# Gathered edges of a graph network: their place in TensorE's order, an earlier rows stage, and edge one-hots made by DVE in each layer

## The chip, the cores and the metric

One Trainium2 chip, one of its cores. The metric is the device time of one launch in microseconds (us). TensorE is PE in the profile (PEld its weight loads), VectorE DVE, ScalarE ACT, GpSimd POOL, SyncE SP.

## What is computed

Seven rounds of message passing over one graph of 6,250 nodes and 100,000 edges: five GRU steps on rows `h @ w`, a decoder with a layer norm, and two mean layers with a second norm.

```python
def step(h, w):
    m = h @ w
    agg = jax.ops.segment_sum(m[src], dst, num_segments=n_nodes)
    gi = agg @ gru_wih.T + gru_bih
    gh = h @ gru_whh.T + gru_bhh
    ...
    return ((1.0 - z) * n + z * h, None)
...
def layer(h, W, b):
    s = jax.ops.segment_sum(h[edge_src], edge_dst, num_segments=n)
    neigh_mean = s / denom
    return jax.nn.relu((h + neigh_mean) @ W + b)
```

What matters here is the `segment_sum`, which every layer does once over all edges.

## The kernel before, in words

The nodes lie in 49 tiles of 128, in 7 strips of 7 tiles. The first 270 us build a matrix of edge counts in HBM. Then come layers 0 to 6, each of which sums the messages in two ways.

- **Dense.** For six units n = 0 to 5 (strips 0, 1, 2, 3, 4 and the first 512 columns of strip 6, the narrow one) PE multiplies the rows of all 49 source tiles with the counts. A unit goes through c = 0 to 6, chunks of 8, 8, 8, 6, 6, 6 and 7 source tiles (`CUTS`); SP loads the counts of each chunk into `ring` when the last reader has left it. These are the matmuls of line 1252 (L1252), of 448 or 512 columns.
- **Gathered.** The other ten target tiles (strip 5 and three tiles of strip 6) are summed edge by edge: 180 gathered chunks of 128 edges in each layer, 18 for a tile. POOL gathers 128 rows of `m_rows` by an indirect DMA into one of 12 slots (L420), and PE multiplies them with the chunk's one-hot of targets (L1325 and L1326, high and low part of the rows). A slot is gathered into again after PE has used it (`edge_used`). POOL starts a layer's gathers when the rows of all strips are in HBM (`rows_out`), and takes them in order.

**Edge one-hots.** `edge_onehot` on DVE (L899) compares the targets of a tile's 18 chunks with 0 to 127: 2,304 elements on 128 partitions, into one of two buffers of `edge_hot`. Before the change that is done ten times, in layer 0; SP stores each in HBM (`hot_keep`, L355) and loads it again in layers 1 to 6 (`hot_load`, L361).

**The order on PE** is written out: for each layer, n and c, `due(n, c)` gives the gathered chunks, in two lists. `before` runs ahead of that (n, c)'s stages and dense matmuls, `after` behind them; the border is where a new target tile begins. Of the earlier strips' results, `PLANS` places stages at an (n, c): `sums` (DVE), `gates0` and `gates1` (18 matmuls each, L1332 to L1334), `rows` (L1358, the rows for the next layer), in the decoder `dec1`, `dec2` (L1381), `x1T` (L1388), in the mean layers `hid` (L1401), `y` (L1408), `mean` (L1418). Strip 6's stages run in unit 0 of the next layer, strip 4's in unit 5. `due` of before is a rule for all layers: a dense tile takes 1.0, a unit 49, the first gather comes at 45, each further one 1.3 later. All engines walk the same (n, c) loop; DVE makes a one-hot, and SP stores or loads one, at the (n, c) at which a tile ends (`tile_ends`).

Of the kernel before, what the change touches and what calls it, by code (L numbers as in the profile page):

```python
# [5 lines left out]
P = 128  # L6
STRIPS = 7
# [43 lines left out]
FIRST_GATHER, GATHER, TILE_TIME, UNIT_TIME = 45.0, 1.3, 1.0, 49.0  # L51
# [17 lines left out]
def at(strip, **chunks):  # L69
# [27 lines left out]
def due(n, c):  # L97
    def until(n, c):
        if (n, c) == (UNITS - 1, STRIPS - 1):
            return GT * NCH  # L100
        tiles = min(2 * CUTS[c + 1], TILES) * (DENSE[n][1] / W)
        when = n * UNIT_TIME + tiles * TILE_TIME
        return max(0, min(GT * NCH, int((when - FIRST_GATHER) / GATHER)))

    low = 0 if (n, c) == (0, 0) else until(n - (c == 0), (c - 1) % STRIPS)
    chunks = list(range(low, until(n, c)))
    cut = next((k for k, i in enumerate(chunks) if i % NCH == 0), len(chunks) if low % NCH else 0)
    return chunks[:cut], chunks[cut:]
# [19 lines left out]
def fast_path(nc, again, pool_dma, x, xT, src, dst, enc_w1T, enc_b1, enc_w2T, enc_b2, conv_w, wihT, whhT, bih, bhh,  # L128
# [12 lines left out]
    hot_d = nc.dram_tensor("edge_hot", (GT, P, NCH * P), u8, kind="Internal").ap()  # L141
# [8 lines left out]
    with ctx:  # L150
# [129 lines left out]
        edge_hot_in = [sem(f"edge_hot_in{i}") for i in range(2)]  # L280
        edge_hot_out = [sem(f"edge_hot_out{i}") for i in range(2)]
        every = [e.num for e in (*s.values(), *a_ready, *kept, *edge_hot_in, *edge_hot_out)]
# [20 lines left out]
        def _(sp):  # L303
# [49 lines left out]
            def hot_keep(j):  # L353
                sp.wait_ge(s["edge_set"], j + 1)
                sp.dma_start(hot_d[j, :, :], edge_hot[:, j % 2, :]).then_inc(edge_hot_out[j % 2], 16)  # L355

            def hot_load(layer, j, of):
                sp.wait_ge(s["edge_used"], of)
                if layer == 1:
                    sp.wait_ge(edge_hot_out[j % 2], 16 * GT // 2)  # L360
# [2308 lines left out]
```

## Time and profile before

| | us |
|---|---|
| median of three runs (2511.83 to 2520.87) | 2513.12 |
| the profiled execution's own time | 2509.22 |
| its span, first to last instruction | 2508.0 |
| PE busy | 2216.9 (88%) |
| POOL busy | 1312.9 (52%) |
| DVE busy | 830.6 (33%) |
| ACT busy | 494.1 (20%) |

The span has 271.7 us ahead of the first dense matmul, seven layers, and 24.3 us from the last mean stage of PE to the end. A busy PE is not PE at its peak, since matmuls overlap; POOL's busy time is descriptor work for the gathers. Times in the rows are from the span's start.

### The profile page before, as it was taken

How to read it: one execution, taken by the hardware profiler on the slowest of the kernel's cores; microseconds unless marked ns; L12 is line 12 of the kernel's file. 1: busy time of each engine (PE TensorE's matmuls, PEld its weight loads, DVE VectorE, ACT ScalarE, POOL GpSimd, SP SyncE). 2: the span in 40 equal slices, each digit the busy share in tenths (PEclk: the TensorE clock that was granted, in tenths of full speed). 3: DMA queues.
4: the chain of work that ended last, by engine and by line, in shares of the span. 5: the costliest groups of instructions: out<-in, count | busy, mean ns of one | idle time of the engine just before them, and what ended most of it. 6: DMA issues, size and time to landing. Idle time of an engine off the chain costs nothing.

```text
span 2508.0 us, 33054 instructions
## 1 busy us (share of the span) xinstructions
PE 2216.9 (88%) x13508; PEld 1374.6 (55%) x13508; DVE 830.6 (33%) x1532; ACT 494.1 (20%) x611; POOL 1312.9 (52%) x1285
## 2 busy tenths in 40 slices
PE   5566899999999999999999999999989999898995
PEld 2455555565565655556556565566654555455452
DVE  5999822242122321223222232233452001102122
ACT  3677311121111211112111121121231000100000
POOL 2000276651677617766167761766533767437773
PEclk8567899999999999999999999999999999999997
DMA  3246455545555455544555445565354555655663
GB/s 116 94 172 205 179 180 153 157 121 169 160 187 158 131 163 168 183 151 121 166 171 188 156 134 161 170 201 180 111 177 137 191 187 179 197 178 194 231 199 79
DMA packets 225645, 410.90 MB, mean 164 GB/s; under 512 B 118911, under 2 KB 159229, under 8 KB 224718
## 3 DMA queue, kind: packets, MB, share of 16 engines
q1 hardware_dynamic: 76294, 276.35, 32.2%
q0 software_dynamic: 41040, 84.20, 12.1%
q10 hardware_dynamic: 108152, 48.16, 7.2%
q8 instruction: 109, 1.79, 0.3%
q14 instruction: 50, 0.41, 0.0%
HBM read 341.15 MB, written 67.44 MB: 163 GB/s over the span
## 4 chain that ended last, share of the span: by engine, by line
PE 67%; DMA 10%; DVE 10%; issue 7%; POOL 5%; ACT 1%; POOLq 0%; ACTq 0%; DVEq 0%
PE banks L1252 45%; DMA scratch<-m_rows,idxT 9%; POOL scratch L420 5%; PE banks L1332 4%; PE banks L1333 3%; PE banks L1334 3%; PE banks L1325 2%; DVE scratch L784 2%; DVE scratch L787 2%; PE banks L1326 2%; PE banks L1358 1%; PE banks L1401 1%; PE banks L1408 1%; DVE scratch L782 1%; PE banks L1244 1%
## 5 line engine op out<-in xcount | busy, mean ns | idle before, releaser
L420 POOL DMA_INDIRECT scratch<-m_rows,idxT x1260 | 1295.4, 1028 | 1061.2 <-issue 329.2
L1252 PE MATMUL banks<-ring,parts 128*128 128x448 fp8e3 (+1 forms) x4312 | 869.4, 361 | 4.3 <-ACT ring L471 1.7
L1252 PE MATMUL banks<-ring,arena 128*128 128x448 fp8e3 (+1 forms) x3234 | 646.6, 359 | 0.0
L1252 PEld LDWEIGHTS banks<-ring,parts 128*128 128x128 f16 x4312 | 421.2, 99 | 407.4 <-issue 40.1
L1252 PEld LDWEIGHTS banks<-ring,arena 128*128 128x128 f16 x3234 | 314.2, 99 | 298.5 <-issue 20.9
L1325 PE MATMUL banks<-scratch 128*128 128x128 fp8e3 x1260 | 182.3, 222 | 120.7 <-DMA scratch<-m_rows,idxT 118.6
L1325 PEld LDWEIGHTS banks<-scratch 128*128 128x128 f16 x1260 | 123.0, 98 | 165.5 <-DMA scratch<-m_rows,idxT 137.3
L1219 PE MATMUL banks<-scratch 128*128 128x125 f16 x1010 | 111.4, 286 | 86.2 <-DVE scratch L787 75.4
L1326 PE MATMUL banks<-scratch 128*128 128x128 fp8e3 x1260 | 182.0, 222 | 0.0
L526 ACT ACTIVATE arena<-banks,c_gate 128x448 f32<-128x448 f32 x70 | 44.3, 633 | 635.2 <-PE banks L1334 635.2
L1012 DVE SCALAR_TENSOR_TENSOR arena<-banks,c_hh,arena 128x448 f32<-128x448 f32 x70 | 47.9, 684 | 346.8 <-ACT arena L526 346.8
L1006 DVE TENSOR_TENSOR parts<-banks,parts 128x896 f16<-128x896 f32 x21 | 22.9, 1092 | 379.7 <-ACT parts L543 379.7
L1219 PEld LDWEIGHTS banks<-scratch 128*128 128x128 f16 x1010 | 89.5, 129 | 106.8 <-DVE scratch L787 96.7
L1326 PEld LDWEIGHTS banks<-scratch 128*128 128x128 f16 x1260 | 124.3, 99 | 22.2
L975 DVE TENSOR_SCALAR gate_in<-banks,undo_b 128x448 fp32r<-128x448 f32 (+1 forms) x60 | 39.0, 650 | 245.4 <-PE banks L1252 245.0
L1332 PE MATMUL banks<-gate_in,w_hh 128*128 128x448 f32 x210 | 87.2, 415 | 12.3 <-DVE arena L1014 11.3
L467 ACT ACTIVATE ring<-banks 128x1250 int16<-128x1250 f32 (+1 forms) x54 | 83.1, 1567 | 21.6 <-PE banks L1219 19.5
L1332 PE MATMUL banks<-gate_in,w_ih 128*128 128x448 f32 x210 | 78.2, 372 | 7.2 <-DVE gate_in L974 7.2
L522 ACT ACTIVATE scratch<-banks,undo_b 128x128 f32<-128x128 f32 x60 | 22.0, 367 | 316.9 <-PE banks L1326 313.7
L784 DVE TENSOR_TENSOR scratch<-scratch,iota_h 128x1280 f16<-128x1280 f16 x101 | 82.8, 820 | 0.0
L787 DVE TENSOR_TENSOR scratch<-scratch 128x1250 f16<-128x1250 f16 x101 | 81.2, 804 | 0.0
L1333 PE MATMUL banks<-gate_in,w_hh 128*128 128x448 f32 x210 | 80.4, 383 | 0.0
(220 smaller groups left out, 1825.8 us busy)
## 6 DMA issues: line engine op xcount, KB each, us to landing
ring<-pair_counts SPq DMA_DIRECT2D x136, 896.0 KB, 4.6
ring<-pair_counts SPq DMA_DIRECT2D x102, 672.0 KB, 4.5
scratch<-m_rows,idxT POOLq DMA_INDIRECT x1260
scratch<-edge_hot SPq DMA_DIRECT2D x60, 288.0 KB
pair_counts<-ring SPq DMA_DIRECT2D x3, 5600.0 KB, 16.7
ring<-pair_counts SPq DMA_DIRECT2D x28, 512.0 KB, 4.1
m_rows<-parts ACTq DMA_DIRECT2D x56, 224.0 KB
pair_counts<-arena SPq DMA_DIRECT2D x2, 5600.0 KB, 16.8
```

The source lines that it names most:

```text
L420: pool.indirect_dma_start(edge_rows[:, n % SLOTS, :], None, rows_d[layer % 2], bass.IndirectOffsetOnAxis(ap=idxT[:, i:i + 1], axis=0), bou ...
L467: last = act.activation(to, of, ACT.Copy)
L784: dve.tensor_tensor(hot_lo[:, n % 2, :, :, :], couples(loT, c, BW).unsqueeze(2).broadcast_to((P, HB, P, 2)), iota_h[:, :, :].unsqueeze(1). ...
L787: dve.tensor_tensor(hot_mv[:, n % 2, :, :, :, :], hot_q[:, n % 2, :, :, :].unsqueeze(3).broadcast_to((P, HB, PAIRS, WIN, 2)), hot_rel[:, m ...
L1012: my.did(dve.scalar_tensor_tensor(half(t_g, b), psG[:, 3, 0:H], c_hh[:, 2:3], half(r_g, b), ALU.add, ALU.mult))
L1219: last = pe.matmul(banks[:, 3 * (n % 2) + w // 4, (w % 4) * P:(w % 4) * P + PAIRS * WIN], hot_lo[:, n % 2, w // 2, :, w % 2], hot_mv[:, n ...
L1252: return pe.matmul(psA[:, b, 0:width], m_rows[layer % 2][:, part, t * P:(t + 1) * P], pair[:, b * H:b * H + width, r], start=t == part == ...
L1325: pe.matmul(edge_ps, edge_rows[:, slot, 0:F], marks, start=k == 0, stop=False, skip_group_check=True)
L1326: pe.matmul(edge_ps, edge_rows[:, slot, F:2 * F], marks, start=False, stop=k == NCH - 1, skip_group_check=True).then_inc(s["edge_used"], 1)
L1332: pe.matmul(psG[:, bank, 0:H], w_high, half(low, b), start=start, stop=False)
L1333: pe.matmul(psG[:, bank, 0:H], w_low, half(high, b), start=False, stop=False)
L1334: return pe.matmul(psG[:, bank, 0:H], w_high, half(high, b), start=False, stop=stop)
```

## The change

`due` takes the layer, and comes from `gather_plan(layer)`, which plays PE's and POOL's clocks with constants for each stage, the dense tiles, the gathers and their landing, and gives each (n, c) the chunks that have landed by the end of its dense matmuls; what is left comes at the last (n, c). The split into `before` and `after` is as it was. Strip 6's `rows` goes from c = 4 to c = 1, its `dec1`, `dec2`, `x1T` from 2, 3, 5 to 1, 2, 4, its `y` from 4 to 2, its `mean` from 2 to 1; strip 4's `rows` from 5 to 4, its `y` from 4 to 3. DVE makes 70 one-hots in place of 10, and the 10 stores and 60 loads on SP's queue go, with their semaphores.

```diff
-FIRST_GATHER, GATHER, TILE_TIME, UNIT_TIME = 45.0, 1.3, 1.0, 49.0
...
-                     5: at(4, sums=0, gates0=0, gates1=1, rows=5), 0: at(6, sums=0, gates0=0, gates1=0, rows=4)})
+                     5: at(4, sums=0, gates0=0, gates1=1, rows=4), 0: at(6, sums=0, gates0=0, gates1=0, rows=1)})
...
-                        0: at(6, sums=0, gates0=0, gates1=0, dec1=2, dec2=3, x1T=5)})
+                        0: at(6, sums=0, gates0=0, gates1=0, dec1=1, dec2=2, x1T=4)})
...
+def gather_plan(layer):
+    rows_at, delay = {"gru": ("rows", 8.0), "decode": ("dec2", 20.0), "mean1": ("y", 10.0)}.get(KINDS[layer - 1] if layer else "", ("", 0.0))
+    clock, begun, issued, used, plan = 0.0, 0.0 if layer == 0 else None, [], [], {}
+    for n in range(UNITS):
+        for c in range(STRIPS):
+            for stage, _, _ in stages(layer, n, c):
+                clock += STAGE_US.get(stage, 0.0)
+                if n == 0 and stage == rows_at:
+                    begun = clock + delay
+            clock += DENSE_US * (min(2 * CUTS[c + 1], TILES) - 2 * CUTS[c]) * DENSE[n][1] / W
+            chunks = []
+            while begun is not None and len(used) < GT * NCH:
+                i = len(used)
+                when = max(begun, issued[-1] + GATHER_US if issued else 0.0, used[i - SLOTS] if i >= SLOTS else 0.0)
+                if when + LANDING_US > clock and (n, c) != (UNITS - 1, STRIPS - 1):
+                    break
+                issued.append(when)
+                chunks.append(i)
+                clock = max(clock, when + LANDING_US) + EDGE_US
+                used.append(clock)
+            cut = next((k for k, i in enumerate(chunks) if i % NCH == 0), len(chunks))
+            plan[n, c] = chunks[:cut], chunks[cut:]
+    return plan
...
+DENSE_US, GATHER_US, LANDING_US, EDGE_US = 0.765, 1.31, 3.0, 0.115
...
-            def hot_keep(j):
...
-            def hot_load(layer, j, of):
...
-            def edge_onehot(j):
-                if j >= 2:
-                    dve.wait_ge(s["edge_used"], (j - 1) * NCH)
-                    dve.wait_ge(edge_hot_out[j % 2], 16 * (j // 2))
+            def edge_onehot(made):
+                j = made % GT
+                if made >= 2:
+                    dve.wait_ge(s["edge_used"], (made - 1) * NCH)
...
-                            if layer == 0 and j + 2 < GT:
-                                edge_onehot(j + 2)
+                            if layer * GT + j + 2 < 7 * GT:
+                                edge_onehot(layer * GT + j + 2)
...
-                    if layer == 0:
-                        pe.wait_ge(s["edge_set"], j + 1)
-                    else:
-                        pe.wait_ge(edge_hot_in[j % 2], 16 * ((layer - 1) * GT // 2 + j // 2 + 1))
+                    pe.wait_ge(s["edge_set"], layer * GT + j + 1)
```

How many of a layer's 180 gathered chunks stand in units 0 to 5: before, in every layer, 3, 37, 38, 38, 37, 27; now 29, 39, 39, 40, 33, 0 in layer 0; 18, 39, 39, 39, 45, 0 in layers 1 to 3; 18, 41, 42, 42, 37, 0 in layer 4; 4, 37, 37, 37, 43, 22 in layer 5; 11, 33, 32, 33, 35, 36 in layer 6, whose last 18 stand behind all dense matmuls.

First place, PE from the end of strip 6's gates, at the start of layer 1, to the first gathered chunk (L1252 is L1251 now, L1358 is L1354, L1325 is L1321, L1334 is L1330). Before, and now:

```order
L1334 MATMUL banks<-gate_in,w_ih 128x448
L1252 MATMUL banks<-ring,arena 128x448 x120
L1358 MATMUL banks<-w_convs,arena 128x128 x7
L1252 MATMUL banks<-ring,arena 128x448 x76
L1325 MATMUL banks<-scratch 128x128
```

```order
L1330 MATMUL banks<-gate_in,w_ih 128x448
L1251 MATMUL banks<-ring,arena 128x448 x32
L1354 MATMUL banks<-w_convs,arena 128x128 x7
L1251 MATMUL banks<-ring,arena 128x448 x64
L1321 MATMUL banks<-scratch 128x128
```

The rows of strip 6 stand 88 dense matmuls earlier, and the first chunk 100 earlier.

Second place, PE around strip 4's rows in unit 5 of layer 0, as before and as now:

```order
L1325 MATMUL banks<-scratch 128x128
L1326 MATMUL banks<-scratch 128x128
L1358 MATMUL banks<-w_convs,arena 128x128 x7
L1252 MATMUL banks<-ring,parts 128x512 x12
L1325 MATMUL banks<-scratch 128x128
```

```order
L1330 MATMUL banks<-gate_in,w_ih 128x448
L1251 MATMUL banks<-ring,parts 128x512 x44
L1354 MATMUL banks<-w_convs,arena 128x128 x7
L1251 MATMUL banks<-ring,parts 128x512 x38
L1328 MATMUL banks<-gate_in,w_hh 128x448
```

No gathered chunk is left between the dense matmuls of unit 5; next come the gates of strip 6.

Third place, DVE in layer 1, from the end of a strip's second gates to the next strip's sums; before, and now:

```order
L1027 TENSOR_TENSOR arena<-arena 128x448
L1000 TENSOR_TENSOR gate_in<-hT,gate_in 128x896
L1006 TENSOR_TENSOR arena<-banks,arena 128x896
L904 MEMSET banks 128x384
L975 TENSOR_SCALAR gate_in<-banks,undo_b 128x448
```

```order
L1026 TENSOR_TENSOR arena<-arena 128x448
L999 TENSOR_TENSOR gate_in<-hT,gate_in 128x896
L898 TENSOR_TENSOR scratch<-dstT,iota_h 128x2304
L1005 TENSOR_TENSOR parts<-banks,parts 128x896
L903 MEMSET banks 128x384
L898 TENSOR_TENSOR scratch<-dstT,iota_h 128x2304
L974 TENSOR_SCALAR gate_in<-banks,undo_b 128x448
```

Two one-hots (L898) stand there that were none of DVE's work in this layer.

## Rows read from the trace of the kernel before

**Rows 1.** Windows by layer, 0 to 6: stretch, length, busy PE, PEld, DVE, ACT, POOL; clock.
```profile
271.73:587.61 315.88, 294.84 (x1738) 179.36 (x1739) 118.17 (x157) 43.38 (x66) 193.37 (x182) 0.96 0.55 174
587.61:901.68 314.07, 295.91 (x1790) 184.39 (x1789) 80.62 (x126) 47.85 (x73) 183.25 (x180) 0.98 0.52 160
901.68:1219.20 317.52, 299.24 (x1789) 186.84 (x1788) 80.19 (x121) 47.85 (x73) 182.65 (x180) 0.97 0.51 158
1219.20:1529.67 310.47, 295.12 (x1791) 184.01 (x1789) 80.17 (x121) 47.86 (x73) 182.63 (x180) 0.99 0.52 162
1529.67:1871.97 342.30, 317.72 (x1898) 201.90 (x1897) 122.95 (x278) 77.03 (x103) 185.71 (x180) 0.98 0.53 164
1871.97:2186.78 314.81, 287.28 (x1711) 166.47 (x1710) 49.01 (x79) 31.20 (x44) 182.83 (x180) 0.95 0.57 178
2186.78:2483.74 296.96, 264.46 (x1574) 144.78 (x1573) 62.26 (x175) 13.02 (x27) 184.74 (x180) 0.95 0.58 187
```
**Rows 2.** Waits of the whole span: who waited for whom, us in total, times, longest.
```profile
PE banks L1325 <- DMA scratch<-m_rows,idxT: 118.6, 92, 4.2
```
**Rows 3.** Timeline of PE, start of layer 1: start, us, what, [idle before].
```profile
597.57 22.87 PE L1252 MATMUL banks<-ring,arena 128*128 128x448 fp8e3 x120
620.28 1.73 PE L1358 MATMUL banks<-w_convs,arena 128*128 128x128 f32 x14
...
636.27 0.22 PE L1326 MATMUL banks<-scratch 128*128 128x128 fp8e3 x1
...
636.72 0.22 PE L1326 MATMUL banks<-scratch 128*128 128x128 fp8e3 x1
638.74 0.23 PE L1325 MATMUL banks<-scratch 128*128 128x128 fp8e3 x1 [1.80 <-DMA scratch<-m_rows,idxT]
...
642.24 0.29 PE L1325 MATMUL banks<-scratch 128*128 128x128 fp8e3 x1 [3.22 <-DMA scratch<-m_rows,idxT]
```
**Rows 4.** Timeline of POOL: the first gathers of layers 1, 5 and 6.
```profile
628.34 1.03 POOL L420 DMA_INDIRECT scratch<-m_rows,idxT  x1 [51.07 <-DMA m_rows<-arena]
...
632.28 1.00 POOL L420 DMA_INDIRECT scratch<-m_rows,idxT  x1 [0.30 <-issue]
...
1919.18 0.99 POOL L420 DMA_INDIRECT scratch<-m_rows,idxT  x1 [62.24 <-DMA m_rows<-arena]
...
2228.09 0.99 POOL L420 DMA_INDIRECT scratch<-m_rows,idxT  x1 [48.85 <-DMA m_rows<-parts]
```
**Rows 5.** Groups of POOL in layer 1: count, busy us, mean ns, idle before by releaser.
```profile
L420 POOL DMA_INDIRECT scratch<-m_rows,idxT x180 | 183.3, 1018 | 130.6 <-DMA m_rows<-arena 51.1 <-issue 45.1 <-PE banks L1326 34.4
```
**Rows 6.** Timeline, layer 0: two one-hots, and gathers that met one.
```profile
332.56 2.56 DVE L899 TENSOR_TENSOR scratch<-dstT,iota_h 128x2304 uint8<-128x2304 f16 x1 [0.71 <-PE banks L1326]
333.07 2.92 POOL L420 DMA_INDIRECT scratch<-m_rows,idxT  x1 [2.01 <-PE banks L1326]
...
508.02 2.12 POOL L420 DMA_INDIRECT scratch<-m_rows,idxT  x1 [5.37 <-PE banks L1326]
...
537.74 1.16 POOL L420 DMA_INDIRECT scratch<-m_rows,idxT  x1 [3.77 <-PE banks L1326]
...
537.94 2.55 DVE L899 TENSOR_TENSOR scratch<-dstT,iota_h 128x2304 uint8<-128x2304 f16 x1
```
**Rows 7.** Timeline of PE: stages in layers 0, 1 and 4, and layer 6's last dense matmuls.
```profile
528.45 0.45 PE L1332 MATMUL banks<-gate_in,w_hh 128*128 128x448 f32 x1
...
856.83 1.78 PE L1358 MATMUL banks<-w_convs,arena 128*128 128x128 f32 x14
...
1791.41 3.32 PE L1388 MATMUL banks<-ident,arena 128*128 128x128 f32 x14 [3.25 <-DVEq L1090]
...
2476.24 5.36 PE L1252 MATMUL banks<-ring,parts 128*128 128x512 fp8e3 x14
```
**Rows 8.** Groups of PE, unit 5 of layer 1 (856.8 to 901.7).
```profile
L1325 PE MATMUL banks<-scratch 128*128 128x128 fp8e3 x29 | 4.4, 223 | 2.9 <-DMA scratch<-m_rows,idxT 2.8
```
**Rows 9.** Page, part 6: DMA issues, the loads of one-hots.
```profile
scratch<-edge_hot SPq DMA_DIRECT2D x60, 288.0 KB
```

More of the change, by code:

```diff
@@ L94, in stages @@
     return [(stage, of, strip) for when, stage, strip in PLANS[KINDS[of]][n] if when == c]
[L97 to L108, printed above, removed]
@@ L113, in tile_ends, with due @@
+STAGE_US = {"gates0": 3.7, "gates1": 3.7, "rows": 1.8, "dec1": 1.6, "dec2": 1.8, "x1T": 1.8, "hid": 3.2, "y": 3.6, "mean": 1.8}
+DENSE_US, GATHER_US, LANDING_US, EDGE_US = 0.765, 1.31, 3.0, 0.115
+GATHERS = [gather_plan(layer) for layer in range(7)]
+def due(layer, n, c):
+    return GATHERS[layer][n, c]
+def tile_ends(layer, n, c):
+    before, after = due(layer, n, c)
     return [i // NCH for i in before + after if i % NCH == NCH - 1]
@@ L279, in fast_path @@
         kept = [sem(f"strip_kept{i}") for i in range(2)]
-        edge_hot_in = [sem(f"edge_hot_in{i}") for i in range(2)]
-        edge_hot_out = [sem(f"edge_hot_out{i}") for i in range(2)]
-        every = [e.num for e in (*s.values(), *a_ready, *kept, *edge_hot_in, *edge_hot_out)]
+        every = [e.num for e in (*s.values(), *a_ready, *kept)]
         used = range(min(every), max(every) + 1)
@@ L374, in _ @@
                             load(layer + (n + 1) // UNITS, (n + 1) % UNITS, c)
-                        for j in tile_ends(n, c):
-                            if layer == 0 and j + 1 < GT:
-                                hot_keep(j + 1)
-                            to, tile = divmod(layer * GT + j + 2, GT)
-                            if 0 < to < 7:
-                                hot_load(to, tile, (layer * GT + j + 1) * NCH)
         @block.gpsimd
@@ L515, in tiles_out @@
             def tiles_out(layer, n, c):
-                for j in tile_ends(n, c):
+                for j in tile_ends(layer, n, c):
                     act.wait_ge(s["edge_used"], (layer * GT + j + 1) * NCH)
@@ L1160, in _ @@
                             kinds[of](of, strip, stage)
-                        for j in tile_ends(n, c):
-                            if layer == 0 and j + 2 < GT:
-                                edge_onehot(j + 2)
+                        for j in (tile_ends(layer, n, c) if layer < 7 else ()):
+                            if layer * GT + j + 2 < 7 * GT:
+                                edge_onehot(layer * GT + j + 2)
                 if layer == 1:
@@ L1305, in wait_edges_read @@
             def wait_edges_read(layer, n, c):
-                ended = sum(len(tile_ends(a, b)) for a in range(UNITS) for b in range(STRIPS) if (a, b) <= (n, c))
-                tiles = min(layer * GT + ended, 7 * GT)
+                ended = [len(tile_ends(layer, a, b)) for a in range(UNITS) for b in range(STRIPS) if (a, b) <= (n, c)] if layer < 7 else []
+                tiles = layer * GT + sum(ended)
                 if tiles:
@@ L1425, in _ @@
                     for c in range(STRIPS):
-                        before, after = due(n, c) if layer < 7 else ((), ())
+                        before, after = due(layer, n, c) if layer < 7 else ((), ())
                         for i in before:
```

14 lines of the change are left out of this document (2 added, 12 removed).

## The prediction

> **What bounds the kernel now.** I read the windows by layer first, then who waits for whom, then the timelines of PE, POOL and DVE in single layers. The seven layers take 2212 of 2508 us, and PE is busy in 89 to 95% of each [rows 1]: the bound is PE, and POOL is busy in little more than half. What PE loses to gathers is 118.6 us in 92 waits [rows 2], some 17 per layer. The change can win that at most, and what the halved clock after a stall costs; the granted clock is 0.95 to 0.99 in the layers [rows 1]. The reader should see that POOL is not idle for lack of work: between layers it has none (51.1 us in layer 1), and within one it waits 34.4 us for PE to free a slot [rows 5]. Its own pace is one gather in 1.31 us (632.28 less 628.34, over 3) [rows 4], so 180 take at least 234 us of a layer of 314. The new order decides by which of the two is late.
>
> **Earlier rows of strip 6.** In layer 1, PE does 120 dense matmuls in 22.71 us, 0.189 each, then the rows at 620.28 [rows 3]; the first gather starts at 628.34, 8.06 later [rows 4]. With 88 dense matmuls fewer ahead, both come 16.65 us earlier: the first gather 24.1 us from the layer's start (587.61) [rows 1], in place of 40.7. The gates' results must be ready behind 32 dense matmuls (6.06 us). They now have 22.7 us; the chain is five short operations, and I price this at 0, or 2 us per layer if they are late. In the decoder the stage moves by 24 matmuls, 4.5 us; in layer 5, `y` moves by 56, 10.6 us.
>
> **The new places of the chunks.** In layers 0 to 4 none is left in unit 5. So the end of a layer is: last gather lands, then a fixed rest of PE. And the planner compares a gather's landing with the end of the dense matmuls of an (n, c), while `before`, most of the chunks, runs ahead of that (n, c)'s stages and dense matmuls. With gates and 32 dense matmuls that is some 10 us sooner than planned. PE must wait there once, and is then 10 us behind the plan, with fewer slots to spare for POOL. That is the step on which my sign rests: the gathers become the bound of these layers.
>
> The path of a GRU layer (1 to 3), term by term:
> - start to first gather: 24.1.
> - 180 gathers: 234.0, and 3.8 for those that took longer than 1.00 (183.3 less 179.5) [rows 5]: 237.8.
> - one-hots, next part: 14.4.
> - waits of POOL for a slot: now 34.4 [rows 5]. In unit 4 the two gates with their dense matmuls, 2 x 9.8 us, have one chunk between them, while 12 slots last 15.7 us: at least 4. Most of today's waits come from chunks placed long after their landing, and these go. I take 12, nearer the low end; the bounds are 4 and 34.
> - landing: gather 6 of layer 1, issued at 634.9, lets PE go on at 638.74, gather 7 at 642.24 [rows 3], 3.9 and 6.1 after issue. Of this 1.3 is in the gathers' term; I take 2.6.
> - the rest of PE, from strip 5's rows (856.83) [rows 7] to the layer's end (901.68) [rows 1]: 44.85, less 27 chunks of 0.11 (0.45 for four) [rows 3] and 2.9 of stall [rows 8]: 39.0.
>
> Sum 329.9, against 314.07, 317.52 and 310.47 [rows 1], mean 314.0: +15.9 each, +48.
>
> Layer 4 begins alike, and its chunks end ahead of `x1T` of strip 3 (1791.41) [rows 7]; from there to 1871.97 are 80.6 us, less 25 chunks not hidden in the decoder's own waits, 77.8. With 180 gathers at 240.2 (185.71 busy) [rows 1] and 8 for slots: 24.1 + 240.2 + 14.4 + 8 + 2.6 + 77.8 = 367.1, +25. Layer 0 starts its gathers 0.9 ahead of its dense matmuls; 237.8 + 16 (ten one-hots) + 12 + 2.6, and from the gates of 528.45 [rows 7] to 587.61 59.2 less 37 chunks and about 3 of stall, 52: 319.5, +4. Layer 5: first gather 47.2 from its start (1919.18 less 1871.97) [rows 1, 4], now 42.7; + 237.8 + 14.4 + 6 + 2.6 + 3 for the last dense chunk = 306.5, -8. Layer 6: first gather 41.3 after its start [rows 1, 4], now 30.7; + 239.2 + 12.8 + 2 + 2.6 + 1 = 288.3. Its last chunks stand behind the dense matmuls, so that those of 2476.24 [rows 7] no longer follow them: -9.
>
> Together 48 + 25 + 4 - 8 - 9 = **+60 us**.
>
> **One-hots on DVE.** 60 more of 2.56 us [rows 6] are 154 us on an engine busy for a third: DVE itself has room. Each waits on DVE for PE to end a tile; queued behind it are the next sums and gates, and ACT and PE wait for those. But dense matmuls follow the tile's last chunk on PE, 4.5 us or more, and cover the 2.56; so sums and gates wait rarely; I take 0, and up to 20 us if one in three holds a chain by 1 us. What they cost is POOL's time. A gather that begins while a one-hot runs ends only after it: 2.92 us in place of 1.00, with its end 0.87 behind the one-hot's (335.99 and 335.12) [rows 6]. Eight one-hots stand alone in layer 0; six met such a gather, from 2.92 down to 2.12 us, mean 2.60, so +1.60. One gather had begun 0.20 ahead of the one-hot and took 1.16, and one one-hot met none. With POOL seldom idle, nine in a layer meet one: 9 x 1.60 = 14.4. The low bound is the mean over all eight, 1.22 each (11.0); the high one the whole 2.56 (23.0).
>
> The Trainium skill ("SBUF — State Buffer", Who interferes with whom) has it that a DVE instruction with two SBUF inputs contends with a GpSimd instruction that reads SBUF, and not with one that only writes it. If a gather counted as one that only writes descriptors, the one-hots would cost nothing and the sum would be that of the third rival; the rows above contradict this here. The same page (SBUF: two separate sides) calls the shared ports a lock for the whole instruction; the price by it is the high bound.
>
> **SP's queue** loses 10 stores and 60 loads of 288 KB [rows 9]. No wait for them is among PE's, and the ring loads stand ahead of them in each (n, c): 0, or up to 10 us gained through gathers that land sooner. The stores of the rows, on ACT's queue, move with the rows, past nothing that is waited for. Strip 4's rows one chunk earlier: 0, nothing waits there.
>
> The sum against the profiled execution, 2509.2: 2569. The median of the runs is 4 above it, so I say 2573.
>
> **Rivals.**
> 1. *POOL pays the full length of each one-hot.* 61 hits x 0.96 more = 59: 2632. For it: POOL is never idle in the new order. Against: none of the eight shows over 1.93.
> 2. *The gathers bound the layers, but slots hardly wait:* 1.22 per one-hot and 4 fewer us of slot waits in each of layers 0 to 4: 61 x 0.38 + 20 = 43 less, about 2530; with slot waits at 4 in all of them 2515. No change, more or less.
> 3. *Faster: POOL does not become the bound.* It decides when a layer's gathers take under 248 us (314 less 24.1, 2.6 and 39.0) from first to last. If one-hots fall in POOL's pauses (14.4 off each layer) and slot waits are halved (6 each): GRU layers -4.5 each, layer 4 +7, layer 0 -18, layers 5 and 6 -26 and -23: -74, so 2439. For it: the rows come 16.65 us earlier, and 118.6 us of stalls are there to be won. Against: the chunks of `before`, run ahead of the time for which they were planned.
> 4. That the change does not do what it says: the order of rows and one-hots on the engines excludes it.
>
> **Chances.** Forecast 0.50, rival 1 0.15, rival 2 0.14, rival 3 0.21. A measurement of this kernel tells 0.5%, 12.6 us, from no change. Rival 3 is faster, most of rival 2 is the middle: faster 0.20, same 0.11, slower 0.69. The range leaves out the outer half of rival 3 and the end of rival 1: 2465 to 2645.
>
> **What would show it.** Right: the first gather of layer 1 some 24 us after its start; 70 L898 on DVE, most with a gather of 2 to 3 us beside them; POOL's 180 gathers over 255 us or more in layers 1 to 4; GRU layers of 325 to 335, waits of L1321 for gathers above 150 us in total, none in unit 5; layers 5 and 6 shorter. Wrong: if GRU layers come under 314, if the gathers' stretch is under 248, or if PE waits for DVE (one-hots ahead of sums and gates) by more than 20 us in total.

## The result, and the profile after

The changed kernel takes 2611.1 us (median of 4 runs, 2609.6 to 2612.9); beside it on the same chip the kernel before took 2517.0. The ratio is 1.0373, with a 95% interval of 1.0344 to 1.0403: slower by 94 us, where +60 was forecast. The profiled executions have spans of 2610.8 and 2508.0, 102.8 apart; the one of before lay at the low end of its runs.

The windows by layer, 0 to 6, of the changed kernel (columns as in [rows 1]):

```profile
275.32:598.35 323.03, 296.18 (x1738) 182.76 (x1739) 123.06 (x159) 43.38 (x66) 197.80 (x182) 0.94 0.50 159
598.35:934.64 336.29, 306.76 (x1790) 193.30 (x1789) 105.42 (x136) 47.73 (x73) 196.82 (x180) 0.95 0.46 140
934.64:1272.26 337.62, 307.57 (x1791) 193.94 (x1789) 104.94 (x131) 47.74 (x73) 196.36 (x180) 0.94 0.46 140
1272.26:1610.23 337.97, 307.99 (x1790) 193.94 (x1789) 104.94 (x131) 47.75 (x73) 197.71 (x180) 0.94 0.46 140
1610.23:1987.76 377.53, 334.32 (x1898) 211.85 (x1897) 147.86 (x288) 76.90 (x103) 196.46 (x180) 0.93 0.47 142
1987.76:2297.55 309.79, 286.87 (x1710) 168.86 (x1709) 72.01 (x88) 31.20 (x44) 195.60 (x180) 0.96 0.54 168
...
2297.55:2587.75 290.20, 257.12 (x1575) 143.93 (x1573) 85.18 (x184) 12.91 (x27) 200.08 (x180) 0.95 0.58 186
```

Against [rows 1], layer by layer: +7.2, +22.2, +20.1, +27.5, +35.2, -5.0, -6.8. POOL's 180 gathers take 13 to 15 us more in layers 1, 2, 3, 5 and 6, and 11 more in layer 4. PE does the same matmuls in 8 to 17 us more busy time in layers 1 to 4, at a lower granted clock.

Who waits for whom, over the whole span (us, times, longest), in the changed kernel:

```profile
DVE scratch L898 <- PE banks L1322: 313.4, 37, 31.8
...
PE banks L1321 <- DMA scratch<-m_rows,idxT: 176.5, 109, 4.2
...
POOL scratch L419 <- PE banks L1322: 129.0, 144, 7.9
```

PE's waits for gathers are up from 118.6 [rows 2]. DVE waits long for PE before its one-hots, which shows only that it had nothing else to do.

Layer 1 by its path. The first gather, in POOL's timeline, and POOL's group of the layer:

```profile
622.41 1.03 POOL L419 DMA_INDIRECT scratch<-m_rows,idxT  x1 [85.60 <-DMA m_rows<-arena]
```

```profile
L419 POOL DMA_INDIRECT scratch<-m_rows,idxT x180 | 196.8, 1093 | 158.9 <-DMA m_rows<-arena 85.6 <-issue 47.8 <-PE banks L1322 25.4
```

And PE at the end of its gathered chunks:

```profile
897.17 0.23 PE L1321 MATMUL banks<-scratch 128*128 128x128 fp8e3 x1 [0.40 <-DMA scratch<-m_rows,idxT]
...
897.91 1.83 PE L1354 MATMUL banks<-w_convs,arena 128*128 128x128 f32 x14 [0.46 <-ACT scratch L521]
```

The first gather comes 24.06 after the layer's start, the last one ends at 892.49, 270.08 later; PE is at strip 5's rows 5.42 after that, and at the layer's end 36.73 later. Together 336.29. POOL is idle 158.9 us in the group, of which 85.6 lie ahead of the first gather. The other 73.3 are 179 gaps of 0.30 (53.7) and 19.6 of real waits. On the same measure the kernel before had 25.8 in layer 1: 79.5 idle behind the first gather [rows 5], less 53.7. The gathers are one chain from 622 to 892, and PE follows it.

### The profile page after: what moved, and what is told of

It is laid out like the page before. It is cut to its first block, busy times and chain, and to the rows that moved or that the text cites. A ratio compares the mean times of both kernels' runs of the same rounds, so it can differ in the third digit from the quotient of the medians.

```text
span 2610.8 us, 33016 instructions
## 1 busy us (share of the span) xinstructions
PE 2261.4 (87%) x13508; PEld 1417.5 (54%) x13508; DVE 980.2 (38%) x1592; ACT 493.8 (19%) x611; POOL 1399.0 (54%) x1285
## 3 DMA queue, kind: packets, MB, share of 16 engines
q0 software_dynamic: 41040, 84.20, 11.5%
q8 instruction: 108, 1.77, 0.3%
## 4 chain that ended last, share of the span: by engine, by line
PE 66%; DMA 10%; DVE 9%; issue 7%; POOL 5%; ACT 1%; POOLq 0%; ACTq 0%; DVEq 0%
PE banks L1251 44%; DMA scratch<-m_rows,idxT 9%; POOL scratch L419 5%; PE banks L1328 4%; PE banks L1329 4%; PE banks L1330 4%; PE banks L1321 2%; DVE scratch L783 2%; DVE scratch L786 2%; PE banks L1322 2%; PE banks L1354 2%; PE banks L1404 1%; PE banks L1397 1%; PE banks L1243 1%; DVE scratch L781 1%
## 5 line engine op out<-in xcount | busy, mean ns | idle before, releaser
L419 POOL DMA_INDIRECT scratch<-m_rows,idxT x1260 | 1381.0, 1096 | 1082.9 <-issue 340.5
L1251 PE MATMUL banks<-ring,parts 128*128 128x448 fp8e3 (+1 forms) x4312 | 863.9, 359 | 2.8 <-ACT ring L470 1.7
L1251 PE MATMUL banks<-ring,arena 128*128 128x448 fp8e3 (+1 forms) x3234 | 642.9, 357 | 0.0
L1251 PEld LDWEIGHTS banks<-ring,parts 128*128 128x128 f16 x4312 | 419.8, 99 | 400.4 <-issue 30.4
L1251 PEld LDWEIGHTS banks<-ring,arena 128*128 128x128 f16 x3234 | 313.7, 98 | 295.4 <-issue 15.2
L1321 PE MATMUL banks<-scratch 128*128 128x128 fp8e3 x1260 | 183.8, 223 | 178.7 <-DMA scratch<-m_rows,idxT 176.5
L898 DVE TENSOR_TENSOR scratch<-dstT,iota_h 128x2304 uint8<-128x2304 f16 x70 | 178.7, 2554 | 314.7 <-PE banks L1322 313.4
L1321 PEld LDWEIGHTS banks<-scratch 128*128 128x128 f16 x1260 | 123.4, 98 | 224.1 <-DMA scratch<-m_rows,idxT 196.8
L1218 PEld LDWEIGHTS banks<-scratch 128*128 128x128 f16 x1010 | 90.2, 130 | 107.1 <-DVE scratch L786 96.1
L1328 PE MATMUL banks<-gate_in,w_hh 128*128 128x448 f32 x210 | 100.2, 477 | 12.6 <-DVE arena L1013 11.3
L1330 PE MATMUL banks<-gate_in,w_hh 128*128 128x448 f32 x210 | 91.6, 436 | 0.0
L1329 PE MATMUL banks<-gate_in,w_hh 128*128 128x448 f32 x210 | 91.5, 435 | 0.0
## 6 DMA issues: line engine op xcount, KB each, us to landing
pair_counts<-ring SPq DMA_DIRECT2D x3, 5600.0 KB, 16.5
```

The costliest lines, as they stand in the source:

```text
L419: pool.indirect_dma_start(edge_rows[:, n % SLOTS, :], None, rows_d[layer % 2], bass.IndirectOffsetOnAxis(ap=idxT[:, i:i + 1], axis=0), bou ...
L898: dve.tensor_tensor(edge_hot[:, j % 2, :].rearrange("p (k d) -> p k d", d=P), dstT[:, j * NCH:(j + 1) * NCH].unsqueeze(2).broadcast_to((P, ...
L1218: last = pe.matmul(banks[:, 3 * (n % 2) + w // 4, (w % 4) * P:(w % 4) * P + PAIRS * WIN], hot_lo[:, n % 2, w // 2, :, w % 2], hot_mv[:, n ...
L1251: return pe.matmul(psA[:, b, 0:width], m_rows[layer % 2][:, part, t * P:(t + 1) * P], pair[:, b * H:b * H + width, r], start=t == part == ...
L1321: pe.matmul(edge_ps, edge_rows[:, slot, 0:F], marks, start=k == 0, stop=False, skip_group_check=True)
L1328: pe.matmul(psG[:, bank, 0:H], w_high, half(low, b), start=start, stop=False)
```

## Experiments

Each ran 5 or 6 times beside the kernel before, whose median was 2521 to 2523 in these comparisons (the changed kernel's was with 2517). PE's waits are those for gathers over the whole span; the two columns of POOL are for layer 1, gathers busy, and first start to last end.

| kernel | median | ratio, 95% | PE waits | POOL busy | stretch |
|---|---|---|---|---|---|
| changed | 2611.1 | 1.0373 (1.0344 to 1.0403) | 176.5 | 196.8 | 270.1 |
| e_order_stored | 2561.1 | 1.0146 (1.0123 to 1.0169) | 150.3 | 181.5 | 255.4 |
| e_hots_only | 2567.9 | 1.0177 (1.0153 to 1.0201) | 144.9 | 194.8 | 274.8 |
| e_rows_only | 2499.7 | 0.9900 (0.9882 to 0.9918) | 107.5 | 181.6 | 275.1 |
| e_one_source | 2552.7 | 1.0123 (1.0102 to 1.0143) | 144.4 | 182.9 | 257.9 |
| e_slots20 | 2541.4 | 1.0070 (1.0048 to 1.0092) | 136.1 | 195.5 | 250.0 |
| e_rows_one | 2489.6 | 0.9863 (0.9837 to 0.9888) | 96.1 | 183.0 | 271.9 |
| e_planfix | 2505.0 | 0.9926 (0.9902 to 0.9950) | 111.1 | 197.1 | 253.3 |
| e_planfix_l3 | 2424.2 | 0.9603 (0.9581 to 0.9626) | 54.5 | 183.6 | 239.2 |
| e_planfix_stored | 2425.0 | 0.9617 (0.9594 to 0.9640) | 49.3 | 180.2 | 261.7 |
| e_planfix_one | 2417.0 | 0.9579 (0.9556 to 0.9603) | 43.7 | 183.4 | 260.5 |
| e_planfix_s20 | 2399.8 | 0.9511 (0.9487 to 0.9534) | 32.7 | 183.9 | 238.5 |

### The change taken apart

**The order without the one-hots.** The changed kernel with the semaphores, stores and loads of before:

```diff
+            def hot_keep(j):
...
+            def hot_load(layer, j, of):
...
-                            if layer * GT + j + 2 < 7 * GT:
-                                edge_onehot(layer * GT + j + 2)
+                            if layer == 0 and j + 2 < GT:
+                                edge_onehot(j + 2)
```

> The changed kernel's order of rows and chunks, but with the one-hots made ten times in layer 0, stored, and loaded again in layers 1 to 6, as before the change. Theory A (the gathers bound layers 1 to 4, so what a one-hot takes from POOL is on the path): the 13.5 us of POOL per layer go from six layers, 81 us, and a few of PE's waits with them; about 2525 us, 2505 to 2550, and POOL's gathers of a layer in 250 to 258 us in place of 270. Theory B (the one-hots fall into pauses that POOL would have anyway, and the new places of the chunks cost everything): 2590 or more. Theory C (the new order by itself is a gain, the one-hots are the whole loss): under 2500.

Measured: 2561.1, which is +1.46%, 37 us on 2520. That lies between theory A's range, which ended at 2550, and theory B's 2590. The stretch of layer 1 is 255.4, as theory A had it, but the gain on the changed kernel is 50 us by the medians (57 by the ratios), not 81. Its windows of layers 1 to 4:

```profile
600.89:923.93 323.04, 300.25 (x1791) 188.49 (x1789) 80.62 (x126) 47.77 (x73) 181.52 (x180) 0.97 0.52 155
923.93:1251.11 327.18, 302.78 (x1790) 190.57 (x1789) 80.28 (x121) 47.77 (x73) 181.33 (x180) 0.96 0.51 153
1251.11:1578.55 327.44, 303.53 (x1790) 191.13 (x1789) 80.30 (x121) 47.78 (x73) 181.21 (x180) 0.95 0.51 153
1578.55:1949.09 370.54, 329.37 (x1898) 207.96 (x1897) 122.78 (x278) 76.94 (x103) 184.49 (x180) 0.94 0.50 153
```

The one-hots cost 13.3, 10.4, 10.5 and 7.0 us in these layers, and 12.3 in layers 5 and 6 together (from layer 5's start to the end 623.0 against 610.7). POOL's gathers were busy 15.3, 15.0, 16.5, 12.0 and 24.6 us longer: what the one-hots take goes onto the path almost whole in layer 1, by two thirds in 2 to 4, and by half in 5 and 6. The order by itself costs 10.5 in layer 0 (274.51 to 600.89, 326.4) and 9.0, 9.7, 17.0 and 28.2 in layers 1 to 4 against [rows 1], and gives back 25.3 from layer 5 to the end. It is not a gain that one-hots ate up: theory C falls, and B as well; of theory A the mechanism stays, and its size was too large.

**The one-hots without the order.** The kernel before with `edge_onehot` in all layers and no stores or loads:

```diff
-                            if layer == 0 and j + 2 < GT:
-                                edge_onehot(j + 2)
+                            if layer * GT + j + 2 < 7 * GT:
+                                edge_onehot(layer * GT + j + 2)
```

> The kernel before, its order untouched, with DVE making the one-hots in all seven layers, and no stores and loads of them. Theory A (a one-hot takes 1.2 to 1.6 us from POOL, and POOL has 34 us of waits for slots in a layer into which part of it goes): 60 one-hots cost between 10 and 75 us, about 2560. Theory B (POOL's waits hide them all, as the order leaves POOL room): 2510 to 2525. Theory D (one-hots stand on DVE ahead of sums and gates, PE waits for DVE): slower as well, but with waits of PE for DVE up by over 20 us.

Measured: +1.77%, 45 us, inside theory A. PE's waits for DVE at the gates are 11.3 us here as before, so theory D falls. In layer 1 POOL's slot pauses did not swallow the one-hots, though the group of the layer has as much of them as [rows 5]:

```profile
L400 POOL DMA_INDIRECT scratch<-m_rows,idxT x180 | 194.8, 1082 | 133.1 <-DMA m_rows<-arena 53.0 <-issue 46.0 <-PE banks L1303 34.0
```

The pauses for slots still total 34.0, and 11.5 us of gathering came on top of them; the window of the layer is 328.13 for 314.07. In layer 5 they did swallow them. Its group, in the kernel before and in this one:

```profile
L420 POOL DMA_INDIRECT scratch<-m_rows,idxT x180 | 182.8, 1016 | 139.5 <-DMA m_rows<-arena 62.2 <-issue 48.4 <-PE banks L1326 28.8
L400 POOL DMA_INDIRECT scratch<-m_rows,idxT x180 | 195.0, 1083 | 126.5 <-DMA m_rows<-arena 61.5 <-issue 48.4 <-PE banks L1303 16.5
```

POOL is busy 12.2 us longer, its pauses for slots are 12.3 shorter, and the layer takes 315.0 (1919.50 to 2234.50) in place of 314.81 [rows 1]. The two halves, 37 and 45, sum to 82, and the whole change is 94.

**Only the earlier rows.** The kernel before with the changed `PLANS` and nothing else of the change:

```diff
-                     5: at(4, sums=0, gates0=0, gates1=1, rows=5), 0: at(6, sums=0, gates0=0, gates1=0, rows=4)})
+                     5: at(4, sums=0, gates0=0, gates1=1, rows=4), 0: at(6, sums=0, gates0=0, gates1=0, rows=1)})
```

> The kernel before with the earlier places of strip 6's and strip 4's stages alone; the chunks where they were, the one-hots stored and loaded. The rows of strip 6 come 16 us sooner and the chunks stay, so that slots fill ahead of their use: PE's 118.6 us of waits for gathers go down to 70 to 90, and the time to about 2485, 2470 to 2500. If the earlier rows themselves cost something (gates late, PE waiting for DVE or ACT), it is 2515 or more.

Measured: -1.0%, 25 us, so their price was rightly 0. PE's waits went to 107.5 and not to 70 to 90, and the GRU layers are what they were (313.91, 317.33 and 311.92 us against [rows 1]). The gathers start sooner, POOL then waits for chunks that stand where they stood, and the layer ends with the same last chunk. Between the profiled executions, whose spans are only 9.2 apart, it gains in layer 4 (3.4) and from layer 5 to the end (622.1 against 636.0), and is 7.0 later at layer 1's start, of which 4.6 lie ahead of layer 0; I did not follow that. In layers 1 to 3 earlier data were worth nothing to a written order that does not use them sooner.

### Why a one-hot costs POOL anything

DVE and POOL in layer 1 of the changed kernel, timeline:

```profile
707.88 1.00 POOL L419 DMA_INDIRECT scratch<-m_rows,idxT  x1 [0.30 <-issue]
708.64 2.56 DVE L898 TENSOR_TENSOR scratch<-dstT,iota_h 128x2304 uint8<-128x2304 f16 x1 [7.17 <-PE banks L1322]
709.19 2.88 POOL L419 DMA_INDIRECT scratch<-m_rows,idxT  x1 [0.30 <-issue]
```

The gather begins at 709.19 and ends at 712.07, 0.87 behind the one-hot's end (711.20), as in [rows 6]. Beside nine of layer 1's ten one-hots a gather begins, and these nine take 2.11 to 3.32 us, together 14.4 more than nine of 1.00, or 1.60 each; POOL's busy time of the layer rises by 13.5 (196.8 less 183.3). The next edit changes three things of the one-hots at once: one tensor input in place of two, 18 short operations in place of a long one, and the targets (`dstT`) in 32 bits:

```diff
-        idxT, dstT = sb("idxT", [P, GT * NCH], i32), sb("dstT", [P, GT * NCH], f16)
+        idxT, dstT = sb("idxT", [P, GT * NCH], i32), sb("dstT", [P, GT * NCH])
...
-                dve.tensor_tensor(edge_hot[:, j % 2, :].rearrange("p (k d) -> p k d", d=P),
-                                  dstT[:, j * NCH:(j + 1) * NCH].unsqueeze(2).broadcast_to((P, NCH, P)),
-                                  iota_h[:, :, 0].unsqueeze(1).broadcast_to((P, NCH, P)), ALU.is_equal).then_inc(s["edge_set"], 1)
+                for k in range(NCH):
+                    last = dve.tensor_scalar(edge_hot[:, j % 2, k * P:(k + 1) * P], iota_h[:, :, 0],
+                                             dstT[:, j * NCH + k:j * NCH + k + 1], None, ALU.is_equal)
+                last.then_inc(s["edge_set"], 1)
```

> The changed kernel with each one-hot made by 18 operations on DVE of 128x128, each with one tensor and one value per partition for its inputs, in place of one of 128x2304 with two tensors for inputs. If POOL is held by the whole of a two-input operation, gathers beside one-hots are back at about 1.0 to 1.2 us, POOL's busy time of layer 1 at 183 to 186 in place of 196.8, and the time near that of the changed order with stored one-hots, 2520 to 2560. If POOL is held by any work of DVE on these buffers, or each of the 18 holds it anew, POOL's busy time stays at 197 or more and the time at 2600 or more. Should DVE take over 4 us for the 18, PE may wait for one-hots instead, and would show it at L1321 for DVE.

Measured: 2552.7, the first of the three outcomes. The same place of the timeline, with the short one-hots:

```profile
698.28 1.00 POOL L419 DMA_INDIRECT scratch<-m_rows,idxT  x1 [0.30 <-issue]
699.06 3.68 DVE L899 TENSOR_SCALAR scratch<-iota_h,dstT 128x128 uint8<-128x128 f16 x18 [7.18 <-PE banks L1323]
699.58 1.02 POOL L419 DMA_INDIRECT scratch<-m_rows,idxT  x1 [0.30 <-issue]
700.91 1.07 POOL L419 DMA_INDIRECT scratch<-m_rows,idxT  x1 [0.30 <-issue]
702.28 1.00 POOL L419 DMA_INDIRECT scratch<-m_rows,idxT  x1 [0.30 <-issue]
```

DVE works 3.68 us for a tile's one-hots in place of 2.56, and gathers beside it take 1.00 to 1.07 in place of 2.88. So it is not DVE's presence that held POOL. But the time alone does not say whether the one input or the short operations freed it. Other operations of DVE beside gathers, in the same trace, tell more. First two that have one input each:

```profile
283.24 1.49 DVE L924 TENSOR_REDUCE arena<-arena 126x10 f32<-126x1280 f16 x1
283.63 0.99 POOL L419 DMA_INDIRECT scratch<-m_rows,idxT  x1 [0.30 <-PE banks L1323]
284.76 0.49 DVE L922 TENSOR_SCALAR arena<-mid 126x1280 f16<-126x1280 f16 x1
284.93 1.19 POOL L419 DMA_INDIRECT scratch<-m_rows,idxT  x1 [0.30 <-issue]
```

Two inputs, of which one is `banks` (PSUM), and two inputs in SBUF:

```profile
690.25 1.09 DVE L1006 TENSOR_TENSOR parts<-banks,parts 128x896 f16<-128x896 f32 x1 [10.88 <-ACT parts L542]
690.47 1.00 POOL L419 DMA_INDIRECT scratch<-m_rows,idxT  x1 [0.30 <-issue]
...
1775.16 1.07 DVE L1000 TENSOR_TENSOR gate_in<-hT,gate_in 128x896 fp32r<-128x896 f32 x1
1775.35 1.75 POOL L419 DMA_INDIRECT scratch<-m_rows,idxT  x1 [0.31 <-issue]
```

The reduction and the operation that reads `banks` leave the gather at 0.99 and 1.00. The one with both inputs in SBUF holds it until 0.87 behind its own end (1777.10 and 1776.23), and so does the `TENSOR_SCALAR` of 16-bit elements, L922, though it has one input (286.12 and 285.25). The new one-hots are such a `TENSOR_SCALAR`, and they hold POOL too. These two of the 18 stand where the gather of 700.91 began:

```profile
700.63 0.48 DVE L899 TENSOR_SCALAR scratch<-iota_h,dstT 128x128 uint8<-128x128 f16 x2
```

The second ends at 701.11, and the gather at 701.98, 0.87 later. Of the operation that it met, 0.20 us were left, and it took 1.07. So what `e_one_source` gains is by these rows the shortness of each operation, some 0.2 to 0.3 us: a gather waits for the one that it meets and not for the rest of the 18. (They do hold it anew, which I had put with the second outcome, but too shortly to show in the time.) L922 has one input and holds a gather, so that one input would not have been enough. No run makes the one-hots by 18 short operations with two inputs.

The Trainium skill ("SBUF — State Buffer", Who interferes with whom) states that a DVE instruction with two SBUF inputs contends with a GpSimd instruction that reads SBUF, and that one with at most one SBUF input, outside the 2-port perf modes, does not contend with GpSimd. The trace agrees where a gather stood at 2.88 and 1.75 us beside the former, and at 0.99 beside the reduction; that a gather reads SBUF in the sense of that rule is what 2.88 suggests. Whether the `TENSOR_SCALAR` that held gathers ran in a 2-port mode, no view here shows.

### Why the order costs anything

PE and POOL in layer 1 of the changed kernel, where the first gates of unit 1 and 32 dense matmuls stand ahead of 16 chunks (8 of `after`, then 8 of `before` of the next (n, c)):

```profile
658.62 6.23 PE L1251 MATMUL banks<-ring,arena 128*128 128x448 fp8e3 x32
...
661.46 1.00 POOL L419 DMA_INDIRECT scratch<-m_rows,idxT  x1 [0.30 <-issue]
664.68 0.22 PE L1321 MATMUL banks<-scratch 128*128 128x128 fp8e3 x1
...
665.73 0.99 POOL L419 DMA_INDIRECT scratch<-m_rows,idxT  x1 [3.26 <-PE banks L1322]
...
669.59 0.23 PE L1321 MATMUL banks<-scratch 128*128 128x128 fp8e3 x1 [3.41 <-DMA scratch<-m_rows,idxT]
...
672.39 0.72 PE L1328 MATMUL banks<-gate_in,w_hh 128*128 128x448 f32 x1
672.91 0.57 PE L1329 MATMUL banks<-gate_in,w_hh 128*128 128x448 f32 x1
673.28 0.57 PE L1330 MATMUL banks<-gate_in,w_hh 128*128 128x448 f32 x1
```

At 662.46 all 12 slots are full, and POOL stops for 3.26 us. PE takes the 12 in 1.5 us, then idles 3.41 for the gather that POOL could not issue, though dense matmuls were at hand, written behind the chunks. PE and POOL wait for each other in turn. Then the second gates run at 0.37 to 0.38 us each from start to start, not at 0.20 as the first ones did ahead of the stall (657.82, 658.02, 658.22); windows of the changed kernel ahead of the stall, in it and behind it:

```profile
640.00:664.00 24.00, 24.00 (x140) 14.36 (x139) 8.48 (x10) 2.19 (x4) 17.58 (x17) 1.00 0.54 173
664.70:672.30 7.60, 2.29 (x32) 1.72 (x31) 0.00 (x0) 0.00 (x0) 5.05 (x6) 0.95 0.46 155
672.39:676.40 4.01, 4.01 (x13) 3.59 (x12) 0.00 (x0) 0.00 (x0) 3.10 (x4) 0.50 0.18 53
```

The granted clock is 0.50 (1.2 of 2.4 GHz) for the 4 us behind a stretch in which PE was busy for 2.29 of 7.60 us, so a stall is paid a second time as busy time.

Two edits try the two sides of this. More slots, in the same order:

```diff
-SLOTS = 12
+SLOTS = 20
+PLAN_SLOTS = 12
...
-                when = max(begun, issued[-1] + GATHER_US if issued else 0.0, used[i - SLOTS] if i >= SLOTS else 0.0)
+                when = max(begun, issued[-1] + GATHER_US if issued else 0.0, used[i - PLAN_SLOTS] if i >= PLAN_SLOTS else 0.0)
```

> The changed kernel with 20 slots for gathers in place of 12, and the order of all instructions as it is (the plan is still made with 12). In layers 1 to 3 of the changed kernel 180 gathers take 270.1 us: 196.8 busy, 179 gaps of 0.30, and about 20 of waits for PE to free a slot. Theory A (those waits are on the path of each of layers 0 to 4): POOL's gathers come down to 250 to 260 us a layer and the time by 20 to 98 us, to 2513 to 2590. Rival (PE is late for another reason, POOL only follows): POOL's stretch shrinks, the layers do not, and the time is 2600 or more.

Measured: 2541.4, 70 us (by the ratios 76) under the changed kernel, inside theory A. Its group of POOL in layer 1:

```profile
L420 POOL DMA_INDIRECT scratch<-m_rows,idxT x180 | 195.5, 1086 | 139.0 <-DMA m_rows<-arena 84.4 <-issue 47.2 <-PE banks L1323 7.3
```

Idle behind the first gather is 54.6, which is 179 x 0.30 and 0.9 more: the 19.6 us of waits have gone, the stretch is 250.0, and the layer 320.03 (16.3 less).

And the place of the chunks. The planner's list `before` now takes what has landed when the (n, c) begins, and `after`, where a tile is complete, what has landed at its end (`take` does both):

```diff
+            take(before, False, True)
             for stage, _, _ in stages(layer, n, c):
                 clock += STAGE_US.get(stage, 0.0)
...
             clock += DENSE_US * (min(2 * CUTS[c + 1], TILES) - 2 * CUTS[c]) * DENSE[n][1] / W
-            chunks = []
...
+            if len(used) % NCH == 0 or (n, c) == (UNITS - 1, STRIPS - 1):
+                take(after, (n, c) == (UNITS - 1, STRIPS - 1), False)
```

> The changed kernel with a planner that gives the chunks of `before` only where they have landed at the start of their (n, c), and those of `after` where they have landed at its end; its constants, the rows' places and DVE's one-hots are the same. Some (n, c) then have no chunk and others 15 to 20. Theory A (chunks put ahead of stages and dense matmuls by which they were to have landed stall PE, and with it the slots): PE's waits for gathers go from 176.5 to 130 or less and the time to 2500 to 2560, although each one-hot still takes its 1.2 to 1.6 us from POOL. Rival (the places within an (n, c) do not matter, since POOL is the bound either way): 2595 to 2620. Long rows of chunks may empty the slots faster than POOL fills them; then the waits stay and are only elsewhere.

Measured: 2505.0, 106 us (by the ratios 113) under the changed kernel and inside theory A, with the same rows, slots and long one-hots. PE's waits are 111.1, the stretch of layer 1 253.3. The rival falls: the places of the chunks do matter, and with other ones the new order is 0.7% faster than the kernel before although the one-hots still hold POOL (197.1 us busy). The edit moves chunks between (n, c)s and units as well as within them: units 0 to 5 of layers 1 to 3 now hold 13, 39, 44, 34, 44 and 6.

### Both causes removed

The same planner with the 18 short operations of `e_one_source` and 5.0 us for a landing (`HOT_US`, a term for one-hots, is 0 in all these plans):

```diff
-DENSE_US, GATHER_US, LANDING_US, EDGE_US = 0.765, 1.31, 3.0, 0.115
+DENSE_US, GATHER_US, LANDING_US, EDGE_US, HOT_US = 0.765, 1.31, 5.0, 0.115, 0.0
```

> The same planner, with 5.0 us for a gather's landing in place of 3.0, and the one-hots made by 18 operations with one tensor input each. If the two causes are the two above and independent, the 58 us that the one-input form gave in the changed kernel come off this as well, and the longer landing takes some more waits: 2440 to 2490, faster than both kernels. If the changed rows and chunks lose for a reason that is in neither, it is above 2510.

Measured: 2417.0, 4.2% faster than the kernel before, and 23 us below the expected range. The waits of the whole span and the window of layer 1:

```profile
POOL scratch L427 <- PE banks L1331: 187.4, 153, 7.9
...
PE banks L1330 <- DMA scratch<-m_rows,idxT: 43.7, 41, 2.9
```

```profile
570.85:872.90 302.05, 293.35 (x1791) 183.95 (x1789) 116.77 (x306) 47.75 (x73) 183.44 (x180) 0.99 0.53 157
```

PE is busy 293.35 of 302.05 us at a granted clock of 0.99, and POOL waits for PE: PE is the bound again. Which of the two edits gave it (`LANDING_US` back to 3.0, the order of `e_planfix`):

> The planner that gives chunks landed at the start of an (n, c) (2505.0 with 3.0 us for a landing and two-input one-hots; 2417.0 with 5.0 us and one-input one-hots), now with 3.0 us and one-input one-hots: it tells apart what of those 88 us is the one-hots' form. If it is the form as in the changed kernel (58 us there), 2440 to 2455, and the longer landing gave the other 25 to 35; if the landing gave next to nothing, 2415 to 2425; if it gave most, above 2470.

Measured: 2424.2, in the range for a landing that gave next to nothing. The short operations gave 81 us on `e_planfix`, more than in the changed kernel, and the longer landing 7 (the intervals overlap), not the 25 to 35 that I expected. So the price of the long one-hots is not a constant: 58 us in the one order (63 by the ratios), 81 in the other. The stored one-hots of `e_order_stored` under this planner, with 5.0:

> The same planner with 5.0 us for a landing and 12 slots, one-hots made in layer 0 alone, stored and loaded again. In the changed kernel's order the stored form took 2561.1 and the one-input form 2552.7. If the loads of 288 KB cost the same here, 2420 to 2430; if they are hidden where PE is the bound, 2410 to 2420.

Measured: 2425.0, in the first range, 8 us above the short form, with intervals that overlap. The same small difference shows twice more (2561.1 against 2552.7, 2499.7 against 2489.6). It is not the price of the 10 stores and 60 loads of 288 KB alone, for the stored form also makes its ten one-hots of layer 0 by long operations. In those two pairs layer 0 takes 326.4 against 313.0 us, and 318.4 against 305.3: more than the whole difference lies there. What the stores and loads cost is not shown.

Then `e_planfix_one` with more slots:

```diff
-SLOTS = 12
+SLOTS = 20
```

> The fastest version so far (that planner, 5.0 us, one-input one-hots, 2417.0) with 20 slots, known to the planner too. POOL waits 187.4 us for slots there, and PE 43.7 us for gathers. If the slots still set when PE's chunks land, the 43.7 us go down by half and the time to 2385 to 2405. If PE is the bound and POOL's waits for slots are only what it has left over, 2410 to 2425.

Measured: 2399.8, in the first range, though PE's waits went from 43.7 to 32.7 and not by half. It is the fastest version, 4.9% faster than the kernel before (0.9487 to 0.9534).

**DVE's order.** `e_rows_only` with the edits of `e_hots_only` and of `e_one_source`:

```diff
-                            if layer == 0 and j + 2 < GT:
-                                edge_onehot(j + 2)
+                            if layer * GT + j + 2 < 7 * GT:
+                                edge_onehot(layer * GT + j + 2)
```

> The kernel before with the earlier rows stages (alone they gave 2499.7) and with one-hots in each layer made by 18 operations with one tensor input each, its places of the chunks untouched. If one-input one-hots cost POOL nothing and the stores and loads of 288 KB cost a little, it is 2485 to 2500. If DVE's 3.6 us for a one-hot now hold sums and gates back (DVE's order), it is 2510 or more.

Measured: 2489.6. One-hots of 3.6 us on DVE ahead of sums and gates hold nothing back, as the first range had it: PE's waits for DVE at the gates are 11.3 us, as before.

## Why the prediction was right, and where it was not

**The step on which the sign rested held.** `before` runs ahead of the time for which its chunks were planned; the stall at 669.59 is that step in the trace, and `e_planfix`, which changes the chunks' places alone, turns +3.7% into -0.7%. The gathers became the bound of layers 1 to 4. The first gather came at 24.06 (24.1 was forecast). Of L1321 there is no wait in unit 5 of layers 0 to 4, which has none of it, and layers 5 and 6 are shorter. GRU layers came at 336 to 338, above the 325 to 335 that I named.

**The path of a GRU layer, term by term** (layer 1): gathers without one-hots and slot waits 237.0 (183.3 and 53.7) for 237.8; one-hots 13.5 for 14.4 (14.4 by the nine gathers themselves); **slot waits 19.6 for 12**; **from the last gather's end to PE's rows 5.4, where I had 2.6**; the rest 36.7 for 39.0; sum 336.3 for 329.9. The mis-sized term is the slot waits. The 34.4 of [rows 5], from which I took them, holds the 0.30 that lies ahead of every gather; beyond these it was 25.8, and 19.6 is to be held against that. I took a value near the low end, since most of today's waits come from late chunks and those would go. They did, and others came: the largest are like that at 665.73, 16 chunks in a row against 12 slots, and `e_slots20` shows what they were worth. Layers 2 and 3 have the same parts, and their gates of strip 6 take 11.5 us, not 10.0, at the lower clock.

**Layer 4** was +35 for +25: slot waits 14.3 (264.46 less 196.46 and 53.7) for 8; and from the last gather's end to the layer's end 87.4 us, where 80.4 were forecast. I have no experiment on the latter. **Layer 0** was +7 for +4, **5 and 6** -5 and -7 for -8 and -9. Of the 102.8 between the profiled spans, 3.6 lie ahead of the layers, in work that the change does not touch.

**The halved clock** had no term. In layer 1 PE was busy 10.9 us more for the same 1790 matmuls [rows 1], at a granted clock of 0.95 in place of 0.98. In a layer bound by gathers part of this is hidden beside them; the runs do not say how much.

**The split between the causes was wrong,** though the sum was near. By my terms the 60 one-hots were 85 us of the path (five times 14.4, and 12.8), and the new order a gain of 25. Taken alone, the order cost 37, and the one-hots 45 in the order of before and 57 in the new one. So the order was put 62 us too low and the one-hots 28 too high beside it; that the two errors cancel in part is luck. By my own sum it was the one-hots that made the forecast slower, and the sign of the order by itself was wrong. The order's failure was in the slot waits and the clock, above: in `e_order_stored` the real slot waits are 20.2, 22.3, 23.1 and 20.7 in layers 1 to 4, where I had 12, 12, 12 and 8. For the one-hots, the price per hit was right (1.60, nine in layer 1); so was their sum on POOL (83 us for 85, over layers 1 to 6, against the stored form); what failed was to put all of it on the path, where 53 arrived.

**The rivals.** The full length of a one-hot (rival 1): no, 1.60 per hit, and 2632 was above the measurement. (Its 61 hits should be 63 by my own terms, 2 us more.) Slots hardly wait (rival 2): no, 19.6. POOL does not become the bound (rival 3): no in this order, since the stretch is 270 and not under 248. But its claim that there was time to win is what `e_planfix_one` shows. Where the prediction equates free one-hots with this rival's sum, it is short of a step: without the 85 us the forecast would be a gain of 25, and the rival also halves the slot waits. Queued work behind one-hots on DVE: PE's waits in the layers for DVE are as before, 11.3 at the gates in both kernels. The earlier rows at 0: held. SP's queue at 0 to 10 gained: not shown, since the pairs differ in layer 0's one-hots too.

## What to carry to other kernels

A written order that interleaves a slow producer with other work must use each result where it is ready at that point of the order, not at the end of the step that holds it: chunks that were planned for the end of a step and written ahead of it cost more than the earlier start gave (37 us slower with the stored one-hots). When a plan comes out wrong, look for two engines that wait in turn with the ring full on one side and the consumer behind it on the other; more slots and a different place each cure it, and each shows its size. And where a gather engine has no slack, look at how long each single vector operation beside it holds it, not at their sum: 18 short operations of 3.7 us together were cheaper than one of 2.6.

## What the runs showed of the hardware that I had not expected

- An operation of DVE holds an indirect gather of POOL that begins beside it until 0.87 us behind its own end when both its inputs are in SBUF (2.88 us beside a one-hot of 2.56, up to 3.32; 1.75 beside one of 1.07), and also when it is a `TENSOR_SCALAR` of 16-bit elements with one input (1.19 beside one of 0.49). A `TENSOR_REDUCE` of 1.49 us with one input (0.99) and an operation of 1.09 us that reads PSUM and SBUF (1.00) do not.
- 18 operations of 0.2 to 0.3 us that hold gathers in this way, 3.68 us together, leave the gathers that begin beside them in layer 1 at 0.99 to 1.12: a gather waits for the one that it meets and gets in behind it.
- POOL's pauses for slots did not absorb the one-hots in layer 1 (34.0 us of pauses with them, 34.4 without, and a stretch of 274.8) and did in layer 5 (16.5 for 28.8).
- After 5.3 idle us within 7.6, PE's granted clock was 0.50 for 4 us. In `e_planfix_one` it was 0.99 over layer 1.
